# First attention: the probabilities turned by pairs of 64-row transposes, their banks dealt out by halves of the queries

### What is the reference?

```python
B, S, H = (4, 512, 256)                      # queries; the context has 1601 rows
kv = _kv @ W_kv + b_kv                       # _kv: (4, 1601, 256)
k, v = jnp.split(kv, 2, axis=-1)
q = _q @ W_q + b_q                           # _q: layernorm(x), (4, 512, 256)
scores = jnp.einsum('bqh,bkh->bqk', q, k)
attn = jax.nn.softmax(scores, axis=-1)
out = jnp.einsum('bqk,bkh->bqh', attn, v)
hidden = jax.nn.gelu(out @ W1 + b1, approximate=False)
```

### Which lines change?

Twelve of a tile's thirteen key blocks are now turned in two transposes each, of 64 queries by 128 keys: queries 0 to 63 lie in rows 0 to 63 of the array and go to one bank, queries 64 to 127 in rows 64 to 127 to another. The groups are now: key blocks 0 to 7, first half of the queries, in bank 4; the same blocks, second half, in bank 5; blocks 8 to 11, first half, in bank 0; the same, second half, in a part of bank 7. The thirteenth block is still one transpose and now lies in bank 0 behind the third group. ScalarE and VectorE take the halves out in two instructions of 512 columns, two of 256 and one of 128 each, where it was three of 512 and one of 128. The scores' chunk 0 waits for four of VectorE's five instructions, where it waited for three of four.

```diff
--- before.py
+++ after.py
@@ -436,12 +436,21 @@
         TG = [(0, 4), (4, 4), (8, 4), (12, 1)]
         DENSE_AT = [2 * QT + 1, 3 * QT + 2]
         B2_AT = [2 * QT + 2, 3 * QT + 1]
-        TB = [(4, 0), (5, 0), (0, 0), (7, KD * P)]
-
-        def turned_probabilities(g, w=P):
-
-            bank, at = TB[g]
-            return PS[0:w, bank, at:at + TG[g][1] * P].rearrange("p (t q) -> p t q", q=P)
+        HALF = P // 2
+        NG = 5
+        TB = [(4, 0, 0, 8), (5, 0, 0, 8), (0, 0, 8, 4), (7, KD * P, 8, 4)]
+
+        def turned_half(g):
+
+            bank, at, t0, nt = TB[g]
+            return PS[:, bank, at:at + nt * HALF].rearrange("p (t q) -> p t q", q=HALF)
+
+        def half_place(part, g):
+
+            bank, at, t0, nt = TB[g]
+            r = g % 2
+            return part[:, t0:t0 + nt, r * HALF:(r + 1) * HALF]
+        last_turned = PS[0:KLAST, 0, KD * P:(KD + 1) * P]
         CW = (S2 - 1) // 4
 
         def a_sync(sp):
@@ -525,7 +534,7 @@
                     last.then_inc(A["qp"], 1)
 
             def attend(n):
-                pe.wait_ge(A["t_out_dve"], (n + 1) * len(TG))
+                pe.wait_ge(A["t_out_dve"], (n + 1) * NG)
                 wait_past(pe, A["norm"], n - 1)
                 for g, (t0, nt) in enumerate(TG):
                     pe.wait_ge(A["nat_lo"], n // QT * len(TG) + g + 1)
@@ -545,7 +554,7 @@
             def output(b):
                 pe.wait_ge(A["u_lo"], b * QT + QT)
                 pe.wait_ge(A["w_lo"], 4)
-                pe.wait_ge(A["t_out_dve"], (b + 1) * QT * len(TG))
+                pe.wait_ge(A["t_out_dve"], (b + 1) * QT * NG)
                 for m in range(KD):
                     for k in range(KD):
                         last = split_matmul(pe, PS[:, 4 + m, :], [w[:, 1, k, m * P:(m + 1) * P] for w in a_w],
@@ -557,7 +566,7 @@
                 wait_past(pe, A["exp"], 2 * n)
                 for c in (1, 0, 2, 3):
                     if c == 0 and n:
-                        pe.wait_ge(A["t_out_dve"], (n - 1) * len(TG) + 3)
+                        pe.wait_ge(A["t_out_dve"], (n - 1) * NG + 4)
                     if c == 2 and b + 1 < B and n:
                         if i == 2:
                             pe.wait_ge(LN["lo"], (b + 1) * 2 + 2)
@@ -587,14 +596,18 @@
                 pe.wait_ge(A["exp"], 2 * n + 1)
                 if i == 1 and b:
                     pe.wait_ge(A["o_lo"], b * KD)
-                for g, (t0, nt) in enumerate(TG):
-                    if g == 3:
-                        pe.wait_ge(A["exp"], 2 * n + 2)
+                for g in (0, 2):
+                    if g == 2:
                         wait_past(pe, A["u_lo"], n - 1)
+                    t0, nt = TB[g][2:]
                     for t in range(t0, t0 + nt):
-                        w = P if t < KT - 1 else KLAST
-                        last = pe.transpose(turned_probabilities(g, w)[:, t - t0, :], a_p[:, t * P:t * P + w], ident[:, :])
-                    last.then_inc(A["t"], 1)
+                        for r in range(2):
+                            half = slice(r * HALF, (r + 1) * HALF)
+                            one = pe.transpose(turned_half(g + r)[:, t - t0, :], a_p[half, t * P:(t + 1) * P], ident[half, half])
+                            if t == t0 + nt - 1:
+                                one.then_inc(A["t"], 1)
+                pe.wait_ge(A["exp"], 2 * n + 2)
+                pe.transpose(last_turned, a_p[:, (KT - 1) * P:S2], ident[:, :]).then_inc(A["t"], 1)
                 if n:
                     turn_attended(n - 1)
                 if b + 1 < B:
@@ -630,7 +643,7 @@
 
             def attended(n):
                 act.wait_ge(A["ut"], n + 1)
-                act.wait_ge(A["t_out_dve"], min(n + 2, NT) * len(TG))
+                act.wait_ge(A["t_out_dve"], min(n + 2, NT) * NG)
                 act.activation(a_u[0][:, :, n % QT * P:(n % QT + 1) * P],
                                PS[:, 7, 0:KD * P].rearrange("p (k t) -> p k t", k=KD), ACT.Copy).then_inc(A["u_hi"], 1)
 
@@ -673,7 +686,7 @@
                         context(b + 1, k)
                 act.wait_ge(A["nb"], n + 1)
                 if n:
-                    act.wait_ge(A["t"], n * len(TG))
+                    act.wait_ge(A["t"], n * NG)
                 act.activation(a_p[:, 0:4 * CW].rearrange("p (c s) -> p c s", c=4), PS[:, 0:4, 0:CW], ACT.Exp,
                                bias=a_nb[:, i:i + 1], accum_out=a_l[:, i:i + 1]).then_inc(A["exp"], 1)
                 act.activation(a_p[:, 4 * CW:S2], PS[:, 3, CW:CW + 1], ACT.Exp, bias=a_nb[:, i:i + 1]
@@ -681,12 +694,15 @@
                 if i == 1 and b:
                     output(b - 1)
                 wait_past(act, A["u"], n)
-                for g, (t0, nt) in enumerate(TG):
-                    w = P if t0 + nt < KT else KLAST
-                    act.wait_ge(A["t"], n * len(TG) + g + 1)
+                for g in range(4):
+                    act.wait_ge(A["t"], n * NG + g + 1)
+                    if g == 2:
+                        act.wait_ge(A["t"], (n + 1) * NG)
                     if g == 3:
                         wait_past(act, A["ut"], n)
-                    act.activation(a_pt[0][0:w, t0:t0 + nt, :], turned_probabilities(g, w), ACT.Copy).then_inc(A["t_out_act"], 1)
+                    act.activation(half_place(a_pt[0], g), turned_half(g), ACT.Copy).then_inc(A["t_out_act"], 1)
+                    if g == 2:
+                        act.activation(a_pt[0][0:KLAST, KT - 1, :], last_turned, ACT.Copy).then_inc(A["t_out_act"], 1)
                 if n:
                     attended(n - 1)
                 if b + 1 < B:
@@ -824,11 +840,13 @@
                 if n:
                     normalise(n - 1)
                 wait_past(dve, A["u"], n)
-                for g, (t0, nt) in enumerate(TG):
-                    w = P if t0 + nt < KT else KLAST
-                    dve.wait_ge(A["t_out_act"], n * len(TG) + g + 1)
-                    dve.tensor_tensor(a_pt[1][0:w, t0:t0 + nt, :], turned_probabilities(g, w),
-                                      a_pt[0][0:w, t0:t0 + nt, :].bitcast(F32), ALU.subtract).then_inc(A["t_out_dve"], 1)
+                for g in range(4):
+                    dve.wait_ge(A["t_out_act"], n * NG + g + 1 + g // 2)
+                    dve.tensor_tensor(half_place(a_pt[1], g), turned_half(g), half_place(a_pt[0], g).bitcast(F32),
+                                      ALU.subtract).then_inc(A["t_out_dve"], 1)
+                    if g == 2:
+                        dve.tensor_tensor(a_pt[1][0:KLAST, KT - 1, :], last_turned, a_pt[0][0:KLAST, KT - 1, :].bitcast(F32),
+                                          ALU.subtract).then_inc(A["t_out_dve"], 1)
                 if n:
                     attended(n - 1)
                 if b + 1 < B:
@@ -1096,7 +1114,7 @@
             pe.wait_ge(A["o_lo"], (b + 1) * KD)
             for m in range(4):
                 if v == 0:
-                    pe.wait_ge(A["t_out_dve"], NT * len(TG))
+                    pe.wait_ge(A["t_out_dve"], NT * NG)
                 else:
                     pe.wait_ge(M["act"], (v - 1) * 4 + m + 1)
                 for k in range(KD):
```

### What did one profiled run look like?

How to read it: one execution, slowest core, us unless ns; L and a number is a source line. 1 busy time by engine, 2 the same in 40 slices (tenths; PEclk the granted TensorE clock), 3 DMA queues, 4 the chain that set the end, 5 groups by cost and what they waited for, 6 DMA issues and landing times.

```text
span 1545.3 us, 27410 instructions
## 1 busy us (share of the span) xinstructions
PE 1434.1 (93%) x9994; PEld 1137.2 (74%) x9994; DVE 1027.0 (66%) x2472; ACT 761.4 (49%) x1632; POOL 294.9 (19%) x331
## 2 busy tenths in 40 slices
PE   6899999989797978889999999988999999999998
PEld 6898988875464555566666666665889999999997
DVE  6767763656354766777677776785577667776763
ACT  4556662436353455657777776765353222222221
POOL 0000002250342242300000000020224233333321
PEclk9999999999898988999999999999999999999999
DMA  9423104033353110010000000001006645555351
GB/s 346 144 79 107 49 1 164 7 130 109 116 153 104 57 50 28 4 41 5 8 25 8 26 1 29 2 2 33 28 4 136 139 119 123 124 119 127 86 105 57
DMA packets 78190, 115.71 MB, mean 75 GB/s; under 512 B 7447, under 2 KB 51813, under 8 KB 77797
## 3 DMA queue, kind: packets, MB, share of 16 engines
q1 hardware_dynamic: 74981, 105.50, 24.5%
q0 software_dynamic: 3072, 8.39, 1.7%
HBM read 95.00 MB, written 18.87 MB: 74 GB/s over the span
## 4 chain that ended last, share of the span: by engine, by line
PE 54%; DVE 5%; ACT 3%; issue 3%; another core or an unknown queue 0%; DVEq 0%; ACTq 0%
PE PS L67 13%; PE PS L68 12%; PE PS L69 12%; PE PS L2580 5%; PE PS L2607 5%; PE PS L2622 3%; PE PS L2594 3%; ACT c_pr L2691 2%; DVE c_sm L2800 1%; DVE c_pr L2809 1%; DVE c_u L2813 1%; ACT c_pt L2700 0%; PE PS L1901 0%; DVE st L336 0%; DVE c_c L2775 0%
## 5 line engine op out<-in xcount | busy, mean ns | idle before, releaser
L1974 ACT ACTIVATE d_hf<-PS,C 128x512 f32<-128x512 f32 x160 | 108.9, 690 | 265.0 <-PE PS L69 262.7
L2700 ACT ACTIVATE c_pt<-PS 100x512 f32<-100x512 f32 x256 | 138.8, 595 | 110.0 <-PE PS L2594 103.2
L945 POOL CAST d_h<-d_hf 128x512 fp32r<-128x512 f32 x160 | 127.8, 812 | 307.6 <-DVE d_hf L2056 251.8
L67 PE MATMUL PS<-d_w,d_h 128*128 128x256 f32 x640 | 183.3, 286 | 1.4 <-issue 1.4
L68 PE MATMUL PS<-d_w,d_h 128*128 128x256 f32 x640 | 181.0, 283 | 0.0
L69 PE MATMUL PS<-d_w,d_h 128*128 128x256 f32 x640 | 181.0, 283 | 0.0
L2691 ACT ACTIVATE c_pr<-c_sm,c_mn 128x400 f32<-128x400 f32 x256 | 158.5, 626 | 43.5 <-DVE c_mn L2800 43.5
L2800 DVE CUSTOM_DVE_ANT_0 c_sm<-PS,c_mw 128x400 f32<-128x400 f32 x256 | 136.1, 569 | 27.1 <-PE PS L2580 18.8
L950 DVE TENSOR_TENSOR d_h<-d_hf,d_h 128x512 fp32r<-128x512 f32 x160 | 131.8, 881 | 13.1 <-POOL d_h L945 13.1
L2056 DVE TENSOR_TENSOR d_hf<-d_hf,d_wb 128x512 f32<-128x512 f32 x128 | 90.3, 713 | 70.8 <-ACT d_hf L1974 70.3
L347 POOL TENSOR_TENSOR rs<-ve,halfneg 128x4 f32<-128x4 f32 x12 | 12.5, 1040 | 605.2 <-DVE ve L342 556.9
(11 more groups left out here) (310 smaller groups left out, 3208.5 us busy)
## 6 DMA issues: line engine op xcount, KB each, us to landing
d_wb<-wscratch SPq DMA_DIRECT2D x64, 512.0 KB, 7.4
a_cT<-ctxT SPq DMA_DIRECT2D x4, 1601.0 KB, 8.0
a_raw_nat<-ctx SPq DMA_DIRECT2D x4, 1536.0 KB
zs<-e_zero SPq DMA_DIRECT2D x2, 2944.0 KB
ys<-e_y SPq DMA_DIRECT2D x46, 128.0 KB
e_z<-zs SPq DMA_DIRECT2D x10, 512.0 KB
d_w1r<-l_w SPq DMA_DIRECT2D x10, 512.0 KB, 4.0
d_w2r<-l_w SPq DMA_DIRECT2D x10, 512.0 KB, 5.4
```

Of the source, the lines that this page charges most:

```text
L67: pe.matmul(out, w[0], x[0], start=first, stop=False)
L945: i = eng.tensor_copy(mem["h"][b % 2][0][:, m, :], mem["hf"][:, m, :])
L1974: act.activation(memD["hf"][:, m, :], PS[:, m, :], ACT.Silu, bias=C[:, b1 + g * 4 + m:b1 + g * 4 + m + 1]).then_inc(DM["act"], 1)
L2700: act.activation(c_pt[u % 2][0:KW, :, :, i * P + r * DH:i * P + (r + 1) * DH].rearrange("p h t q -> p (h t) q"), PS[0:KW, BT + r, :].rearr ...
```

### What were the times without the change?

| | before |
|---|---|
| time, median of 3 | 1547.7 us (1546.1 to 1550.45) |
| the profiled execution's own time | 1547.24 us |
| its span | 1545.3 us |
| PE busy | 1434.1 us (93%) |
| DVE busy | 1027.0 us (66%) |
| ACT busy | 761.4 us (49%) |
| busy from 75 to 225 us of the span (three windows added): PE, DVE, ACT | 144.0, 105.5, 93.9 us |
| granted TensorE clock from 75 to 225 us | 1.00 |

### What was predicted before the run?

TensorE is busiest, but where the change acts it waits for VectorE. Nine tiles at -0.05, six at +0.1 and the last at -0.6 gave about -0.5 us: 1547.0 us expected, range 1542.5 to 1550.5 us.

### What happened to the run time?

Run time went up by 0.53%.

The changed kernel takes 1554.48 us, the median of 13 runs (1550.76 to 1559.17); the kernel before, in its 13 runs, took 1546.1 us (1541.5 to 1550.45). The ratio is 1.0053, with a 95% interval of 1.0038 to 1.0067: about 8.2 us slower, where no change had been forecast. The profiled executions have spans of 1545.3 and 1551.1 us.

The account below looks back on a forecast made before the run.

Parts of the forecast that it names:

- the sum: First attention's 16 tiles: nine times -0.05, six times +0.1, the last tile -0.6, about -0.5 us in all.
- six times 0.1: Three tiles whose scores wait for VectorE's turned layer norm, and others: VectorE's fifth instruction comes 0.1 us later in each.
- That waits for VectorE swallow the gain: Ordinary tiles, next scores' chunk 0: TensorE arrives 0.6 us earlier and waits 0.55 us more for VectorE to empty bank 0.
- the nine waits that the forecast counted as ordinary tiles: Next scores' chunk 0 waiting until VectorE has emptied bank 0, 0.43 us in the tile shown; -0.05 us each.
- The size of the gain: A tile's transposes: about 1.0 us for 1.58, sparing TensorE about 0.6 us a tile, 9 to 10 us over 16.
- That a later instruction costs 0.1 us in six tiles: Tiles whose scores wait behind VectorE's fifth instruction, 0.1 us later than before: six times +0.1 us in the sum.
- That an idle stretch costs only itself: TensorE in ordinary tiles: arriving 0.6 us earlier, it waits 0.55 us more; no further cost of waiting was counted.
- That the last tile would save 0.6 us: Behind the last tile's transposes: MLP matmuls that wait for none of this, so the whole 0.6 us is saved.
- That everything behind the first attention stays as it was: Later stages: the sum held only terms for the 16 tiles, none for code behind the first attention.

### Why was the prediction wrong?

The kernel became 0.53% slower (1.0038 to 1.0067), where 1547.0 us, no change, had been forecast, with at most 1550.5 us. The main cause is two losses that the sum didn't contain. The first is TensorE's clock in the first attention, 3.6 us; the second is the place of code that wasn't changed, 4.8 us. A third and smaller one, 1.2 us, is what is left of the first attention's loss with the clock held up; the sum had 0.6 us for it, six times 0.1. The sum's own terms give -0.45 us, so 1547.2 us from its start at 1547.7; that difference is without weight.

- **That waits for VectorE swallow the gain: right.** In an ordinary tile the next scores' chunk 0 starts 3.38 us after the first transpose, 3.34 before; the wait in front of it grew from 0.43 to 0.83 us. With idle transposes put into the long waits and the code's place restored, the kernel took 1547.59 us, ratio 0.9999 (0.998 to 1.0018): without the two losses the change brings nothing, as forecast. But of the nine waits that the forecast counted as ordinary tiles, five had 0.43 us before; three, in batches' last tiles, had 0.22 us, and the ninth, 1.82 us, was that of the MLP's first matmul behind the last tile.
- **The size of the gain: too large.** The 64-row transposes were put at about 0.03 us each, a pair for a whole one at 0.11, and 0.6 us spared a tile. The pace is 0.032 us (24 in 0.96 us, less one latency of 0.22, over 23 steps), as forecast. But the whole block, put at 1.0 us for 1.58, takes 1.22 us (from 188.92 to 190.14 us), and from the first transpose to the next work it is 1.06 us for 1.42: 0.36 us spared. What the forecast left out is the steps around the whole transpose: 0.15 us from the last half's start to its start, where halves follow each other by 0.032, and 0.17 us from there to the next work, where whole ones follow by 0.11. The Trainium skill, page "TensorEngine Tiling (Array Packing)", section "Key Properties", says that changing the tiling mode drains TensorE. The step of 0.15 us fits that, but no run here separates a drain from anything else. Its section "Restrictions and Gotchas" wants different row tiles in different banks, as the change has them.
- **That a later instruction costs 0.1 us in six tiles: about 0.2 us instead.** Eight half pairs have ScalarE start 0.81 us behind the first transpose, for 0.70 before (189.73 against 188.92, and 187.89 against 187.19), and five instructions take VectorE 0.07 us longer than four. The next maximum comes 7.40 us after the first transpose, for 7.21. It adds up to little: with the clock held up, the first attention from the first batch's last transposes on takes 167.4 us, for 166.2 before. That these 1.2 us are this chain is argued from the pace of a tile; no run shortened it.
- **That an idle stretch costs only itself: wrong, the first failed step.** The forecast let TensorE arrive earlier and wait longer, at no price. In the last tile of the first and the second batch TensorE's wait for VectorE's `a_un`, the scaled attention output, grew from 0.65 to 1.24 us, since VectorE is still busy with the next batch's context, and behind the last tile of all a wait grew from 1.82 to 2.37 us. Behind these three waits, at about 73, 128 and 231 us, the granted clock fell to 0.50 for 3.4 us each, and matmuls of 402 columns took 0.54 us for 0.34. In the third batch the wait grew from 0.26 to 0.68 us and the clock held. From the first batch's last transposes on, the first attention took 171.0 us for 166.2. With six idle transposes in each last tile (0.65 us of work nobody uses) the clock stayed at 1.00 there and the stretch took 167.4 us: 3.6 us come from the clock. The ratio to the kernel before was then 1.0027 (1.0009 to 1.0044), for 1.0053 (1.0038 to 1.0067) in another set of runs. The Trainium skill, page "TensorE: Matmul & The Clock Gate", section "HAM oscillation — how this bites in real kernels", describes waits that bring the clock down and make the next matmuls start cold. The trace agrees, with 1.24 us of wait and a clock of 0.50 behind it. It also shows that a wait's length alone doesn't decide: waits of 1.25 us at 103 and 157 us in the same kernel, and one of 1.82 us before the change, were followed by a clock of 1.00. In front of the two waits of 1.24 us TensorE had waited 0.4 us and done 24 transposes of 64 rows; whether these count for less than whole ones wasn't tried, and what exactly brings the clock down stays open.
- **That the last tile would save 0.6 us: wrong.** It was said that its transposes are followed by matmuls of the MLP that wait for none of this. They do wait for VectorE's last part of the probabilities, 1.82 us before and 2.37 us now, so that nothing of the 0.6 us was kept.
- **That everything behind the first attention stays as it was: wrong, the second failed step.** The 370 instructions that TensorE's program gained moved the code of the last feed-forward stage, which is reached by a jump. It now runs four matmuls, waits 2.09 us for nothing that the profile shows, and has half clock for 6.8 us, partly in that wait; the stage takes 456.3 us for 451.5. The kernel before, with 370 instructions added where they never run, shows the same (2.11 us behind the same matmul, 456.2 us) and has a ratio of 1.0029 (1.0016 to 1.0043). The changed kernel with 142 more, which restores the place within 256 instructions, loses the wait and has 451.3 us. The Trainium skill, page "Runtime: NRT & Kernel Launch", section "Instruction fetch mechanics", says that instructions come in blocks of 16 KiB, 256 instructions, one after the other, and that a taken branch whose target isn't in the blocks at hand has to fetch the target's block before it goes on. The trace agrees: 16.4 KB a packet on the instruction queue, and 1.85 to 2.05 us in front of the jump's first matmul in both kernels. That the place causes the second wait is shown; that the wait is the fetch of the next block is argued, as the profile doesn't name what TensorE waited for and only two places were tried.

In the profiled pair the first attention is 4.5 us longer (3.6 of the clock, 1.2 with the clock held up, less 0.3 in its start) and the last stage 4.8 us, 9.3 together, against 8.2 us by the ratio. By the times, the changed kernel with its code's place restored took 1550.5 us (ratio 1.0007, 0.9986 to 1.0028), with idle transposes alone 1553.98 us, and with both 1547.59 us. So the place is shown by the times and by the traces, and the clock's 3.6 us rest on the traces, one of each kernel: 171.0 and 171.1 us without the idle transposes, 167.4 and 167.5 us with them. How often the clock falls at each of the three places isn't settled: with the code restored and nothing filled it stayed up at 73 us, fell at 128 us, and fell for twice as long, 6.8 us, at 231 us. The idle transposes also moved the code between the first attention and the branch by 48 instructions, which wasn't tried by itself; the place of later code can't explain the first attention's own length.

### What carries over to other kernels?

Ask of a faster TensorE stage not only whether the waits swallow the gain but which long waits grow, and what the clock does behind them: here 0.6 us more in three places cost 3.6 us by the clock, and useless transposes in them won it back. Compare stretches that the change touches with ones that it doesn't before a whole stage is called restored: here a start that happened to be 1 us shorter, with the clock down for 6.8 us where it was 10.2, hid 1.2 us. When a change adds or removes instructions in a program with a branch, compare the first microseconds behind every jump in the two traces; a few instructions in the branch that isn't taken can shift the target, and they show whether a difference comes from the change or from its place. Judge a block of pipelined instructions by the distance to the next work, not by its printed duration.

### What did the runs show of the hardware?

- Code that is never executed cost 0.29% (1.0016 to 1.0043): in three kernels a jump's target stands 370 instructions further on than in the kernel before, or a multiple of 256 from there, and a second wait of 2.1 to 2.4 us follows; in the three others it stands where it did, or a multiple of 256 from there, and there is no second wait. Other places weren't tried.
- The second wait came with half clock for 6.8 us in each of the three kernels (by the windows of the changed kernel: 0.91, 0.50, 0.50, 0.50 and 0.88 in five stretches of 2 us); all in all it cost 4.6 to 4.8 us of the stage.
- A wait of 1.24 us was followed by half clock in three of the four cases at 73 and 128 us in the two changed kernels without idle transposes; waits of 0.58 to 0.66 us in the same places never were, in eight cases in the four others. Waits of 1.25 to 1.27 us at about 103 and 156 us, behind full matmuls, never were either, in eight cases in the four changed kernels.
- The half clock behind such a wait lasted 3.4 us or twice that, 6.8 us, in these traces, and the 10.2 us of it in the first attention cost 3.6 us.
